# Thirteen routed strips instead of fourteen, with three dense expert stages behind the last product

**Profiler page.** How to read it: one execution, slowest core, us unless ns; L and a number is a source line. 1 busy time by engine, 2 the same in 40 slices (tenths; PEclk the granted TensorE clock), 3 DMA queues, 4 the chain that set the end, 5 groups by cost and what they waited for, 6 DMA issues and landing times.

```text
span 1180.1 us, 15039 instructions
## 1 busy us (share of the span) xinstructions
PE 1039.7 (88%) x4660; PEld 772.8 (65%) x4660; DVE 764.3 (65%) x1528; ACT 680.6 (58%) x2208; POOL 202.2 (17%) x312
## 2 busy tenths in 40 slices
PE   0224588899999999999999999999999999999986
PEld 0214467788888888888888888865555554445545
DVE  4666677768687686866767675537666666338743
ACT  5878888889898687876767676611110110013332
POOL 1000000000000000001101010023222332127775
PEclk9966869999999999999999999999999999999989
DMA  9999999999999988989999988678888888899910
GB/s 376 427 427 428 428 403 426 405 421 401 396 387 384 405 321 348 362 304 335 345 343 345 342 309 307 204 244 292 278 284 291 287 273 283 283 312 297 299 55 19
DMA packets 74641, 385.75 MB, mean 327 GB/s; under 512 B 10140, under 2 KB 32894, under 8 KB 58176
## 3 DMA queue, kind: packets, MB, share of 16 engines
q1 hardware_dynamic: 53280, 355.93, 79.1%
q0 software_dynamic: 9312, 22.84, 6.5%
q10 hardware_dynamic: 11968, 6.01, 1.9%
HBM read 370.87 MB, written 15.95 MB: 328 GB/s over the span
## 4 chain that ended last, share of the span: by engine, by line
PE 65%; DMA 14%; ACT 11%; POOL 4%; issue 3%; DVE 2%; POOLq 0%; SPq 0%; DVEq 0%; ACTq 0%
PE bank L951 40%; PE bank L966 20%; DMA raw<-in_adj 12%; ACT discard L600 10%; POOL out L558 4%; DMA prod<-sorted_rows 1%; PE bank L997 1%; PE bank L1011 1%; PE banks_two L1060 1%; PE bank L1080 1%; PE bank L1072 1%; PE bank L1005 1%; DVE prod L729 0%; ACT root L587 0%; PE banks_two L974 0%
## 5 line engine op out<-in xcount | busy, mean ns | idle before, releaser
L600 ACT ACTIVATE discard<-raw 128x512 bf16<-128x512 f32 x920 | 564.9, 616 | 54.7 <-DMA raw<-in_adj 53.6
L951 PE MATMUL bank<-turned,g 128*128 128x256 f32 x2120 | 489.4, 387 | 8.7 <-DVE turned L729 8.2
L951 PEld LDWEIGHTS bank<-turned,g 128*128 128x128 f32 x2120 | 409.3, 194 | 67.0 <-DVE turned L729 9.8
L729 DVE STREAM_TRANSPOSE turned<-raw 128x1024 f32<-128x1024 f32 x265 | 308.4, 1211 | 54.1 <-DMA raw<-in_adj 51.2
L966 PE MATMUL bank<-turned,g 128*128 128x512 f32 x608 | 282.1, 602 | 0.8 <-ACT prod L582 0.8
L966 PEld LDWEIGHTS bank<-turned,g 128*128 128x128 f32 x608 | 108.7, 191 | 104.0 <-issue 102.8
L600 ACT ACTIVATION_READ_ACCUMULATOR discard<-raw 128x1 f32 x920 | 172.6, 188 | 0.0
L483 POOL TENSOR_TENSOR pairs<-part 128x16 f32<-128x16 f32 x32 | 6.7, 208 | 671.6 <-ACT discard L600 671.6
L951 PE MATMUL bank<-prod,g 128*128 128x256 f32 x464 | 112.1, 385 | 4.9 <-DVE prod L729 4.9
L951 PEld LDWEIGHTS bank<-prod,g 128*128 128x128 f32 x464 | 88.6, 192 | 18.7 <-DVE prod L729 6.5
L558 POOL DMA_INDIRECT out<-raw,turned x88 | 88.6, 1007 | 48.0 <-issue 24.4
(11 more groups left out here) (133 smaller groups left out, 685.6 us busy)
## 6 DMA issues: line engine op xcount, KB each, us to landing
raw<-in_adj SPq DMA_DIRECT2D x128, 2048.0 KB, 10.3
turned<-in_adj_t SPq DMA_DIRECT2D x152, 512.0 KB, 4.6
xs<-in_x POOLq DMA_DIRECT2D x32, 256.0 KB, 5.9
raw<-in_pack SPq DMA_DIRECT2D x88, 80.5 KB
sorted_rows<-no_row POOLq DMA_DIRECT2D x22, 262.0 KB, 12.3
prod<-sorted_rows ACTq DMA_DIRECT2D x22, 262.0 KB, 6.7
out<-raw,turned POOLq DMA_INDIRECT x88
turned<-in_L_ffn_W POOLq DMA_DIRECT2D x2, 512.0 KB, 8.1
```

Of the source, the lines that this page charges most:

```text
L600: nc.scalar.activation(discard[:, k % 2, :], raw[:, n % RAW, i, :], ACT.Copy, accum_out=part[:, s % 2, u, i, q:q + 1])\
L729: nc.vector.transpose(dst, src[:, :, :, p[2] % TQ, :]).then_inc(piece_turned, 1)
L951: ins = nc.tensor.matmul(bank[:, HROWS * u:HROWS * u + HROWS], g[:, t, b, :], slot(p)[:, b, :], start=(b == groups[0] and i in opens), sto ...
```

**Old kernel.**

- median of 3 runs (lowest to highest): 1180.28 us (1179.38 to 1181.69)
- the profiled execution: its time, its span: 1181.86 us, 1180.1 us
- TensorE matmuls, busy over the span: 1039.7 us (88%)
- VectorE, ScalarE, GpSimd, busy over the span: 65%, 58%, 17%
- TensorE busy in 1060 to 1100 us: 38.99 of 40 us, granted clock 1.00
- TensorE busy in 1120 to 1140 us: 15.45 of 20 us, granted clock 0.74
- GpSimd busy in 1100 to 1160 us: 45.97 of 60 us
- the DMA engines' busy share in 1060 to 1100, 1100 to 1120, 1120 to 1140 us: 0.95, 1.00, 0.31

**Reference program.**

```python
x = x + relu(A_norm @ layernorm(x) @ W)          # A_norm = D^-1/2 adj D^-1/2, adj is 8192 x 8192
xf = layernorm(x)                                # 8192 rows of 128
idx = argmax(xf @ router_w.T + router_b)         # one of 32 experts for each row
h = relu(xf @ W1[idx] + b1[idx])                 # 32 hidden values
out = x + relu(h @ W2[idx] + b2[idx])
```

**Change tried.** Thirteen strips are routed and three are dense. The groups become 21 and stand two behind every three products, from ten steps after the last routed strip is placed. Messages, routing and choice of the first two dense strips stand among the products, and the expert stages of all three behind the last one. These write their hidden values to the two banks that the products used, and no longer to the banks that the groups use. The last strip's message, flip, route and choose stand between the quarters of the second dense stage, each about one quarter later than before. The order of the weights' loads follows.

```diff
-    NR = 14
+    NR = 13
...
-    FIRST_GROUP = PLACED + 8
-    for n in range(NR, STRIPS - 2):
...
+    FIRST_GROUP = PLACED + 10
+
     for k in range(GROUPS + 2):
-        step(min(end - 1, FIRST_GROUP + k), "group", k)
-    m, n = STRIPS - 2, STRIPS - 1
-    at = max(ready[m], FIRST_GROUP) + 1
+        assert FIRST_GROUP + 3 * k // 2 < end
+        step(FIRST_GROUP + 3 * k // 2, "group", k)
+    assert NR == STRIPS - 3
+    l, m, n = range(NR, STRIPS)
+    for i in (l, m):
+        at = max(ready[i], PLACED + 1) + 1
+        step(at, "message", i)
+        step(at + 4, "flip", i)
+        step(at + 5, "route", i)
+        step(at + 7, "choose", i)
...
-    steps_at.setdefault(end, []).extend([
-        ("experts", m, 0), ("message", n), ("experts", m, 1), ("flip", n), ("experts", m, 2),
-        ("route", n), ("experts", m, 3), ("choose", n), ("emit", m)])
-    for c in range(QUARTERS):
-        steps_at[end] += [("experts", n, c)]
-    steps_at[end] += [("emit", n)]
+    dense = [("experts", l, c) for c in range(QUARTERS)]
+    dense += [("emit", l), ("experts", m, 0), ("experts", m, 1), ("message", n), ("experts", m, 2), ("flip", n),
+              ("experts", m, 3), ("route", n), ("choose", n), ("emit", m)]
+    dense += [("experts", n, c) for c in range(QUARTERS)] + [("emit", n)]
+    steps_at.setdefault(end, []).extend(dense)
...
+        ph = banks[0:2]
...
-            AHEAD = 6
+            AHEAD = 8
...
-                at = PLACED + 9 + 2 * k if k < RING else max(PLACED + 9 + 2 * RING, FIRST_GROUP + AHEAD + k - RING + 2)
+                at = PLACED + 9 + 2 * k if k < RING else FIRST_GROUP + AHEAD + 3 * (k - RING + 2) // 2
...
-                    nc.scalar.activation(hid[k % 3], pz[(c + 1) % 2][:, :], ACT.Relu, bias=b1_t[:, c:c + 1])\
+                    nc.scalar.activation(hid[k % 3], ph[(c + 1) % 2][:, :], ACT.Relu, bias=b1_t[:, c:c + 1])\
...
-                if n > NR:
-                    pe.wait_ge(f_which, n - NR)
+                if n == NR + 1:
+                    pe.wait_ge(f_hot, 1)
+                if n == NR + 2:
+                    pe.wait_ge(f_which, 2)
...
-                    if k2 == 0 and STRIPS - 2 > NR:
-                        pe.wait_ge(f_relu, SLICES * (STRIPS - 2 - NR))
...
-                    if n == STRIPS - 2 and c < 2:
-                        pe.wait_ge(r_res, GROUPS)
-                    bank = pz[(c + 1) % 2]
+                    if n == NR and c == 1:
+                        pe.wait_ge(prod_saved, saved_2[ffn[STRIPS - 1]])
+                    bank = ph[(c + 1) % 2]
...
-                    pe.wait_ge(f_hot, n - NR + 1)
+                    pe.wait_ge(f_hot, max(2, n - NR + 1))
+                    if n > NR:
+                        pe.wait_ge(f_which, n - NR)
```

More of the change, by code:

```diff
@@ L149, in gnn_ffn_kernel @@
     PLACED = at + 10
-    FIRST_GROUP = PLACED + 8
-    for n in range(NR, STRIPS - 2):
[L152 to L156, removed]
-        for c in range(QUARTERS):
-            step(at + 8, "experts", n, c)
-        step(at + 9, "emit", n)
-        FIRST_GROUP = max(FIRST_GROUP, at + 10)
-    for k in range(GROUPS + 2):
-        step(min(end - 1, FIRST_GROUP + k), "group", k)
-    m, n = STRIPS - 2, STRIPS - 1
-    at = max(ready[m], FIRST_GROUP) + 1
-    assert at + 7 < end
[L166 to L169, removed]
-    steps_at.setdefault(end, []).extend([
-        ("experts", m, 0), ("message", n), ("experts", m, 1), ("flip", n), ("experts", m, 2),
-        ("route", n), ("experts", m, 3), ("choose", n), ("emit", m)])
-    for c in range(QUARTERS):
-        steps_at[end] += [("experts", n, c)]
-    steps_at[end] += [("emit", n)]
+    FIRST_GROUP = PLACED + 10
+    for k in range(GROUPS + 2):
+        assert FIRST_GROUP + 3 * k // 2 < end
[8 more added lines that the diff above has]
+        step(at + 7, "choose", i)
+    assert at + 7 < end
+    dense = [("experts", l, c) for c in range(QUARTERS)]
[3 more added lines that the diff above has]
+    steps_at.setdefault(end, []).extend(dense)
     TAIL = end + 1
```

**Outcome.** Change in run time: +0.78%.

The changed kernel takes 1188.62 us (median; 1187.43 to 1192.55) against 1180.37 us of the kernel before: a ratio of 1.0078, 95% interval 1.0064 to 1.0093. It is slower by 0.8%. The profiled execution after has a span of 1188.8 us and a time of 1191.21 us, 2.6 us above the median.

A forecast was written before the change was run, and what follows sets the result against it. TensorE was taken to bound the stretch: products end near 1123, with 3 us of waits 1126; behind them about 63 us (43 + 15.1 + 4.5) give 1189 us, slower, with a range of 1183.5 to 1196.

The forecast's parts named there:

- The third stage: Behind the last product: a third dense strip adds about 15.1 us of TensorE, plus 1 us for merging.
- the last merge: Behind the three dense expert stages: merging the last dense result adds 1 us.
- The products' end: TensorE's products, groups and small matmuls from 1010.3 us end near 1123, with waits 1126: 10 to 11 us earlier.
- the 3 us: Among the products: merge and transfer waits add some 3 us to TensorE's work, moving 1123 to 1126.
- The last strip's hand-over: Last strip's choose directly follows its route: VectorE's chain of about 2.5 us is exposed, and a store wait adds about 1.
- a wait on the first strip's store: The last strip's message must wait for the first dense strip's store, about 1 us.
- the clock: Gaps in TensorE's work may lower the clock; given as a reason for the range, without a size of its own.
- The close: After the last matmul: 8.4 us of merging, storing and closing, as in the kernel before.
- off the end: GpSimd's 84 scattered stores, 108 us from about 1031, should finish near 1142 and no longer end the kernel.
- a slow last product: Kernel before: the last product takes 3.77 us, part of why the products end at 1137 instead of near 1124.

**Why the forecast of a slower kernel was right, and which of its terms were off.**

**Outcome and main cause.** The change puts a third dense expert stage, 15.0 us of TensorE with nothing to hide it, behind the last product. With that stage left out the changed kernel took 1172.2 us instead of 1188.6. What the change gives back is less: the products end 7.0 us earlier, and the time from the last matmul to the end falls from 8.4 to 3.2 us. What made the balance a loss is two new waits. TensorE's wait before the first group of tiles, with the slow matmuls behind it, costs 8.1 us; the exposed routing of the last strip costs 5.4 us, or 4 to 4.5 with the first wait already gone. With both taken out the kernel, three stages and all, took 1176.0 us against 1179.4 us of the kernel before beside it, 0.27% less.

**The third stage: right.** The forecast said 15.1 us of TensorE plus about 1 us for the last merge. The stage took 15.04 us in the trace. The merge cost nothing visible, as it ran beside the next stage's first matmuls.

**The products' end: 4 us off.** The forecast laid down 40 products, 21 groups and the small matmuls from 1010.3 us, near 1123, and added some 3 us for merges and transfers: 1126. They ended at 1130.1. The work was sized well: with the loads of the first tiles moved earlier they ended at 1120.9, and with both waits out at 1123.5. The term that was mis-sized is the 3 us: this one wait cost 8.1. The change places the first dense strip's message (ScalarE's activation of the strip's product, then the root for its norm) before the first group in every engine's program. ScalarE therefore issued the first tiles' loads behind that message and its root, at 1016.2 us. TensorE then sat idle for 5.5 us, and the next 5.3 us ran at a granted clock of 0.50 (1.2 GHz), which cost 2.6 us more. With the loads put ahead of the message they were issued at 1007.8 us, and the kernel took 1180.5 us.

**The last strip's hand-over: right in kind, too small.** The forecast charged about 2.5 us for VectorE's chain between "route" (the matmuls that score the experts) and "choose" (those that turn VectorE's pick) and about 1 us for a wait on the first strip's store. The trace shows 2.27 us of idle time for the chain; the wait on the store did not occur, as ScalarE's message followed the matmuls at once. What the sum left out is the clock, named only as a risk to the range. Behind the idle 2.27 us, 0.42 us of work and 0.69 us of idle time, six matmuls took 5.49 us instead of 3.03, at a granted clock of 0.50; the last stage took 18.1 us instead of 15.1. With the routing moved one quarter earlier, as before, the kernel took 1183.3 us and these matmuls 3.03 us. The slow stretch is not a fixed price: with the first tiles loaded earlier and the same two idle times, the six matmuls took 4.54 us.

The Trainium skill, in "TensorE: Matmul & The Clock Gate", section "What's actually happening", has just two rates, 1.2 GHz for an array that was idle and 2.4 GHz for a busy one; this trace agrees, with 0.50 in the stretches behind both waits and 1.00 in undisturbed ones.

**The close: wrong, and it made up for the rest.** The forecast carried 8.4 us from the last matmul to the end over from the kernel before, as merging, storing and closing of the dense result. In the kernel before those 8.4 us were those of GpSimd's last scattered stores, issued at 1171.7 us, beside the dense result's own. In the changed kernel they began at 1038.4 us instead of the forecast's 1031, the last is issued at 1146.4 us instead of near 1142 (108 us from 1031 would have been 1139), and the close takes 3.2 us. The kernel before with a quarter of its scattered stores left out also closed in 3.2 us, and took 1173.4 us. The forecast had moved these stores "off the end" in its own text and yet kept their time in the sum. So 1189 us against the measured 1188.6 us is partly luck: 4 us too little for the products and 3 us too little for the last stage stand against 5 us too much for the close and 2 us for a merge and a wait that cost nothing.

**Why the products ended late before: only partly settled.** The forecast put the delay from 1124 to 1137 us down to GpSimd's stores and a slow last product. In that kernel VectorE waited five times, 13.7 us in all, for a scattered store to land, and TensorE waited for VectorE 2.22 and 2.34 us in the last groups. With a quarter of the stores left out VectorE waited for none of them, and from the last group's transposes to the first dense stage it took 8.2 us instead of 12.3: the stores' share was 4.1 us here. The products still ended at 1135.0 us, as that run waited 2.5 us for weights at 1076 us, and as groups stand in a row behind one product, where TensorE waited for ScalarE (0.74 and 1.33 us) and the last product took 3.15 us. How the rest is shared out was not tried.

**What to carry to other kernels.**

When work is moved in a table that several engines follow, go through each engine's own order: a DMA issue that stands behind a message inherits all that the message waits for. A short chain of small VectorE steps needs TensorE work between its two ends: here an exposed wait was paid as idle time and again as slow matmuls behind it (5.5 us idle and 2.6 slow; 3.0 us idle and 1.5 to 3.0 slow). Before a closing time is carried over into a sum, find out which engine's work it belongs to: if the change removes that work from the end, its tail goes as well.

**What the runs showed of the hardware.**

- A granted clock of 0.50 followed idle time of 5.5 us, and also 2.27 + 0.69 us of idle time around a matmul burst of 0.42 us; in other stretches it was 1.00 behind idle time of 1.54 us alone (1145 to 1167 us) and of 0.69 us alone (1164 to 1175 us with the routing one quarter earlier). In the kernel before, behind 2.22 us of idle time, eight small matmuls of a group took 1.23 us instead of 0.71, and from 1125.4 to 1137.1 us the granted clock was 0.56. In the changed kernel the slow work behind cost 2.6 and about 3.0 us, and 1.5 us in the second place once the first tiles were loaded earlier.
- A scattered store of a 128-row tile holds GpSimd for 1.27 to 1.28 us in all, over 84 and 88 in these kernels. After the last one was issued the kernel before ran on for 8.4 us; after a plain store of 256 KB, issued at 1186.3 us, the changed kernel ran on for 2.5 us. The Trainium skill, in "GPSIMD Engine Reference", section "8. Key points", has GpSimd as the only engine for indirect DMAs; here all 84 came from it, so fewer or earlier stores are what can take them off the end.
